# Gate and value of a feed-forward's ragged last tile in one product, and its high and low part stacked in rows

## The diff under test

The last tile's 42 gate and 42 value columns are copied to one block of 128 columns of weights (value in columns 0 to 41, gate in 64 to 105, zeros elsewhere), so that one product writes the value to partitions 0 to 41 of a bank and the gate to partitions 64 to 105 of the same bank. The hidden tile is made on partitions 64 to 105. ScalarE writes its high part to those rows of a new tile, and VectorE, in place of GpSimd, writes the low part to rows 0 to 41 of the same tile. The second matrix's last 42 rows stand twice in a new tile, so that one product of 106 rows adds high and low part together; the product with the matrix's low part takes the same rows. Nine small loads for each layer and three memsets at the start of the stage fill the new tiles.

```diff
+            def load_last(layer, weights):
+                for kt in range(KT):
+                    for half in range(2):
+                        at = to_w1 + (2 * kt + half) * FF + FF_FULL
+                        load(w1_last[:, :, kt, half * HEAD:half * HEAD + FF_LAST], weights[:, :, at:at + FF_LAST], ffn_in.sem)
+                to = slice(to_w2 + (FFT - 1) * DIM, to_w2 + FFT * DIM)
+                for rows in (slice(0, FF_LAST), slice(HEAD, LAST_ROWS)):
+                    load(w2_last[rows, :, :], weights[0:FF_LAST, :, to], ffn_in.sem)
+                load(last_cols[HEAD:LAST_ROWS, :], a["layer_cols"][layer, 0:FF_LAST, 11:18],
+                     ffn_in.sem)
...
             def feed_forward(n, layer, next_made):
...
-                for j in range(FFT):
-                    rows = P if j < FFT - 1 else FF_LAST
+                for j in range(FFT - 1):
...
+                now(pe, hidden_ready, n, FFT - 2)
+                up_product(LAST_BANK, lambda r, kt: w1_last[:, r, kt, :]).then_inc(both_done.sem, 1)
                 if next_made is not None:
                     now(pe, unit_ready, next_made, 3)
...
                 for ot in range(KT):
-                    for j in range(FFT):
-                        rows = P if j < FFT - 1 else FF_LAST
+                    for j in range(FFT - 1):
                         now(pe, hh_lo, n, j + 1)
-                        last = mm(ps[:, 6 + ot, :], w2[0:rows, HI, j, ot * P:(ot + 1) * P], hh[0:rows, LO, j, :],
-                                  start=False, stop=(j == FFT - 1))
+                        mm(ps[:, 6 + ot, :], w2[:, HI, j, ot * P:(ot + 1) * P], hh[:, LO, j, :], start=False, stop=False)
+
+                    now(pe, hh_hi, n)
+                    now(pe, last_lo, n)
+                    for r in (HI, LO):
+                        last = mm(ps[:, 6 + ot, :], w2_last[0:LAST_ROWS, r, ot * P:(ot + 1) * P], hh_last[0:LAST_ROWS, :],
+                                  start=False, stop=(r == LO))
                     last.then_inc(w2_done.sem, 1)
...
                 hidden_tile(n, 4)
-                hidden_tile(n, 5)
+                last_hidden_tile(n)
                 scale_unit(n + 1, 3)
+                last_low_part(n)
...
+            def last_hidden_tile(n):
+                j = FFT - 1
+                now(dve, both_done, n)
+                now(dve, ge_ready, n)
+                now(dve, hh_lo, n, j - 1)
+                v.scalar_tensor_tensor(hidden[HEAD:LAST_ROWS, j % 2, :], ps[0:FF_LAST, LAST_BANK, :], last_cols[HEAD:LAST_ROWS, 0:1],
+                                       ge[HEAD:LAST_ROWS, j % 2, :], ALU.add, ALU.mult).then_inc(hidden_ready.sem, 1)
+
+            def last_low_part(n):
+                now(dve, hh_hi, n)
+                v.tensor_tensor(hh_last[0:FF_LAST, :], hidden[HEAD:LAST_ROWS, (FFT - 1) % 2, :], hh_last[HEAD:LAST_ROWS, :],
+                                ALU.subtract).then_inc(last_lo.sem, 1)
...
-                split_hidden(FFT - 1)
+                j, rows = FFT - 1, slice(HEAD, LAST_ROWS)
+                now(act, both_done, n)
+                now(act, hidden_ready, n, j - 1)
+                f(ge[rows, j % 2, :], ps[rows, LAST_BANK, :], ACT.Gelu, bias=last_cols[rows, FFT:FFT + 1]).then_inc(ge_ready.sem, 1)
+                split_hidden(j - 1)
+                now(act, hidden_ready, n)
+                f(hh_last[rows, :], hidden[rows, j % 2, :], ACT.Copy).then_inc(hh_hi.sem, 1)
```

More of the change, by code:

```diff
@@ L42 @@
 FFT = -(-FF // P)
-FF_LAST = FF - (FFT - 1) * P
+FF_FULL = (FFT - 1) * P
+FF_LAST = FF - FF_FULL
 GATE_WEIGHTS = KT * HID + HID + HIDT * DIM
@@ L1104, in stage_windows @@
     EARLY = 4
+    LAST_BANK = 5
+    LAST_ROWS = HEAD + FF_LAST
     with ExitStack() as ctx:
@@ L1161, in stage_windows @@
         hidden = sb("hidden", [P, 2, CHUNK])
+        hh_last = sb("hh_last", [P, CHUNK], BF16)
+        w2_last = sb("w2_last", [P, 2, DIM], BF16)
+        last_cols = sb("last_cols", [P, FFT + 1])
+        w1_last = sb("w1_last", [P, 2, KT, P], BF16)
         with_cos = sb("with_cos", [P, TILE_SLOTS, CHUNK])
@@ L1177, in stage_windows @@
         wo_in = Signal(sem("wn_wo_in"), 16, credit=16)
-        ffn_in = Signal(sem("wn_ffn_in"), 16 * 2, credit=16)
+        ffn_in = Signal(sem("wn_ffn_in"), 16 * 9, credit=16 * 8)
         rope_in = Signal(sem("wn_rope_in"), 16 * 4)
@@ L1184, in stage_windows @@
         filled = sem("wn_filled")
-        edges_zero = sem("wn_edges_zero")
         shift_ready = signal("shift_ready", 3)
         made = sem("wn_made")
-        MASKS, COLUMNS, SPREAD = 3, 5, 6
+        EDGES, MASKS, COLUMNS, SPREAD = 5, 8, 10, 11
         q_col_negated = sem("wn_q_col_negated")
@@ L1226, in stage_windows @@
         normed_ready = signal("normed_ready", KT)
-        a_done = signal("a_done", FFT)
-        g_done = signal("g_done", FFT)
+        a_done = signal("a_done", FFT - 1)
+        g_done = signal("g_done", FFT - 1)
+        both_done = signal("both_done", 1)
         ge_ready = signal("ge_ready", FFT)
@@ L1231, in stage_windows @@
         hh_hi = signal("hh_hi", FFT)
-        hh_lo = signal("hh_lo", FFT)
+        hh_lo = signal("hh_lo", FFT - 1)
+        last_lo = signal("last_lo", 1)
         w2_done = signal("w2_done", KT)
@@ L1315, in _ @@
             exchange_halves(0)
+            sp.wait_ge(made, EDGES)
+            load_last(0, parts)
             with sp.Fori(1, CHUNKS) as n:
@@ L1333, in _ @@
             load(ff_cols[:, :], a["layer_cols"][1, :, 2:20], ffn_in.sem)
+            load_last(1, m["next_layer"])
             with sp.Fori(CHUNKS + 1, TURNS) as n:
@@ L1475, in feed_forward, with up_product @@
             def feed_forward(n, layer, next_made):
+                def up_product(bank, weights):
+                    for kt in range(KT):
+                        last = product_of_parts(nc, ps[:, bank, :], lambda r: weights(r, kt), lambda r: normed[:, r, kt, :],
+                                                start=(kt == 0), stop=(kt == KT - 1))
+                    return last
                 now(pe, normed_ready, n)
                 pe.wait_ge(ffn_in.sem, layer)
-                for j in range(FFT):
-                    rows = P if j < FFT - 1 else FF_LAST
+                for j in range(FFT - 1):
                     if j >= 2:
@@ L1495, in feed_forward @@
                             now(pe, hidden_ready, n, j - 1)
[L1496 to L1500, removed]
+                        at = first + j * P
+                        up_product(bank, lambda r, kt: w1[:, r, kt, at:at + P]).then_inc(done.sem, 1)
                     if j == 1 and next_made is not None:
                         spread_norms(next_made, 1)
+                now(pe, hidden_ready, n, FFT - 2)
+                up_product(LAST_BANK, lambda r, kt: w1_last[:, r, kt, :]).then_inc(both_done.sem, 1)
                 if next_made is not None:
                     now(pe, unit_ready, next_made, 3)
-                for j in range(FFT):
-                    rows = P if j < FFT - 1 else FF_LAST
+                for j in range(FFT - 1):
                     if j == 2 and next_made is not None:
-                        now(pe, ge_ready, n)
+                        now(pe, ge_ready, n, FFT - 1)
                         first_scores(next_made, 0)
@@ L1515, in feed_forward @@
                         for r in (HI, LO):
-                            mm(ps[:, 6 + ot, :], w2[0:rows, r, j, ot * P:(ot + 1) * P], hh[0:rows, HI, j, :],
+                            mm(ps[:, 6 + ot, :], w2[:, r, j, ot * P:(ot + 1) * P], hh[:, HI, j, :],
                                start=(j == 0 and r == HI), stop=False)
                 for ot in range(KT):
-                    for j in range(FFT):
-                        rows = P if j < FFT - 1 else FF_LAST
+                    for j in range(FFT - 1):
                         now(pe, hh_lo, n, j + 1)
-                        last = mm(ps[:, 6 + ot, :], w2[0:rows, HI, j, ot * P:(ot + 1) * P], hh[0:rows, LO, j, :],
-                                  start=False, stop=(j == FFT - 1))
+                        mm(ps[:, 6 + ot, :], w2[:, HI, j, ot * P:(ot + 1) * P], hh[:, LO, j, :], start=False, stop=False)
[4 more added lines that the diff above has]
+                                  start=False, stop=(r == LO))
                     last.then_inc(w2_done.sem, 1)
@@ L1752, in hidden_tile @@
                     now(dve, hh_lo, n, j - 1)
-                v.scalar_tensor_tensor(hidden[0:rows, j % 2, :], ps[0:rows, 4 + j % 2, :], ff_cols[0:rows, 4 + j:5 + j],
-                                       ge[0:rows, j % 2, :], ALU.add, ALU.mult).then_inc(hidden_ready.sem, 1)
+                v.scalar_tensor_tensor(hidden[:, j % 2, :], ps[:, 4 + j % 2, :], ff_cols[:, 4 + j:5 + j], ge[:, j % 2, :],
+                                       ALU.add, ALU.mult).then_inc(hidden_ready.sem, 1)
+            def last_hidden_tile(n):
[9 more added lines that the diff above has]
+                                ALU.subtract).then_inc(last_lo.sem, 1)
```

(30 more changed lines are left out.)

## What the kernel has to compute

```python
h = (h - mu) / jnp.sqrt(var + 1e-05) * lg + lb
h = h @ w1 + b1                      # 256 -> 2 * 682
a, g = jnp.split(h, 2, axis=-1)
h = a * jax.nn.gelu(g, approximate=False)
x = x + h @ w2 + b2                  # 682 -> 256
```

## Where the time went without the edit

| | |
|---|---|
| median of three runs | 1976.26 us |
| profiled execution, its time / its span | 1975.7 us / 1973.9 us |
| TensorE matmul busy | 1778.2 us (90%), 10296 instructions |
| VectorE busy | 1272.4 us (64%), 2786 instructions |
| ScalarE busy | 1120.8 us (57%), 2430 instructions |
| GpSimd busy | 588.2 us (30%), 799 instructions |
| mean granted TensorE clock | 0.959 |

### Its profile

The page is one execution under the profiler, slowest core; times in us unless marked ns, Lnnn a source line. Parts: engine busy times, 40 slices in busy tenths (PEclk is TensorE's granted clock), DMA queues, the critical chain, the costliest instruction groups (busy, mean ns, idle before and its releaser), DMA issues. The chain is left out here.

```text
span 1973.9 us, 33161 instructions
## 1 busy us (share of the span) xinstructions
PE 1778.2 (90%) x10296; PEld 930.0 (47%) x10296; DVE 1272.4 (64%) x2786; ACT 1120.8 (57%) x2430; POOL 588.2 (30%) x799
## 2 busy tenths in 40 slices
PE   3589999769999999999999999999999998668886
PEld 3444444344545545445454454554545545225555
DVE  7654554276585765857658577585675865238987
ACT  4733434455566655666656665666566655237774
POOL 1536757221322413314133141231422413100000
PEclk9889999879999999999999999999999999778998
DMA  3643132311121120211303212021120110211100
GB/s 102 180 124 98 49 97 67 92 44 44 22 64 28 35 50 14 64 41 23 95 17 103 45 22 64 15 49 43 21 64 21 43 43 1 68 43 54 64 22 33
DMA packets 74621, 106.76 MB, mean 54 GB/s; under 512 B 8512, under 2 KB 50240, under 8 KB 74304
## 3 DMA queue, kind: packets, MB, share of 16 engines
q1 hardware_dynamic: 74560, 106.01, 20.9%
HBM read 57.53 MB, written 14.90 MB: 37 GB/s over the span
## 5 line engine op out<-in xcount | busy, mean ns | idle before, releaser
L1863 ACT ACTIVATE norm_work<-masked,neg_top 128x256 f32<-128x256 f32 x512 | 254.5, 499 | 150.6 <-DVE neg_top L1683 82.5
L1963 POOL TENSOR_SCALAR norm_work<-norm_work,inv_sums 128x256 f32<-128x256 f32 x512 | 248.9, 499 | 275.8 <-DVE inv_sums L1691 275.8
L1972 POOL TENSOR_TENSOR wide<-hidden,wide 128x512 bf16<-128x512 f32 x96 | 126.1, 1320 | 580.5 <-ACT wide L1901 580.5
L1683 DVE CUSTOM_DVE_ANT_0 masked<-banks,mask 128x256 f32<-128x256 f32 x496 | 187.6, 418 | 55.0 <-PE banks L1400 54.6
L94 PE MATMUL banks<-oT,layer_parts 128*128 128x512 bf16 (+1 forms) x512 | 195.5, 382 | 6.3 <-DVE oT L1743 4.6
L95 PE MATMUL banks<-oT,layer_parts 128*128 128x512 bf16 (+1 forms) x512 | 194.7, 380 | 0.0
L96 PE MATMUL banks<-oT,layer_parts 128*128 128x512 bf16 (+1 forms) x512 | 194.6, 380 | 0.0
L1417 PE MATMUL banks<-ident,norm_work 128*128 128x128 f32 x1024 | 154.9, 283 | 25.2 <-ACT wide L1870 14.7
L1400 PE MATMUL banks<-kT,q_hat 64*128 64x256 f32 x1024 | 147.5, 408 | 6.2 <-DVE kT L1635 6.2
L1417 PEld LDWEIGHTS banks<-ident,norm_work 128*128 128x128 f32 x1024 | 109.5, 141 | 82.5 <-POOL norm_work L1963 45.2
L1433 PE MATMUL banks<-wide,V 128*64 128x128 f32 x2048 | 143.4, 280 | 0.0
(11 more groups left out here) (324 smaller groups left out, 3674.1 us busy)
## 6 DMA issues: line engine op xcount, KB each, us to landing
halves_swapped<-raw SPq DMA_DIRECT2D x256, 128.0 KB, 2.3
rope<-in_rope SPq DMA_DIRECT2D x64, 256.0 KB, 4.9
late<-in_weights SPq DMA_DIRECT2D x16, 523.0 KB, 5.2
next_layer<-late SPq DMA_DIRECT2D x16, 261.5 KB, 3.7
tk_x<-in_x SPq DMA_DIRECT2D x8, 512.0 KB, 4.1
layer_parts<-lags SPq DMA_DIRECT2D x8, 512.0 KB, 7.8
gate_branch<-ACC SPq DMA_DIRECT2D x8, 512.0 KB, 3.2
x_rows<-in_x SPq DMA_DIRECT2D x8, 512.0 KB, 4.0
```

Of the source, the lines that this page charges most:

```text
L1683: v.tensor_tensor_reduce(masked(u, e), ps[:, bank, at:at + 2 * WINDOW], mask_first[:, :] if first and w == 0 else mask[:, :], 1.0, -MASKED ...
L1863: f(probs[:, u % (DEEP + 1), e, :], masked(u, e), ACT.Exp, scale=-1.0, bias=neg_top[:, u % DEEP, e:e + 1], accum_out=sums[:, w, h:h + 1]). ...
L1963: g.tensor_scalar(probs[:, u % (DEEP + 1), e, :], probs[:, u % (DEEP + 1), e, :], inv_sums[:, w, 2 * p + e:2 * p + e + 1], 1.0, ALU.mult, ...
L1972: g.tensor_tensor(hh[0:rows, LO, j, :], hidden[0:rows, j % 2, :], hh[0:rows, HI, j, :], ALU.subtract)\
```

## Expected

The prediction took TensorE to bound the kernel, with VectorE second at the feed-forward's end. A gain of 1.4 us a turn, 22 us in all, less about 1 us for memsets, was given as 1954 us, range 1946 to 1966.

## Measured

Run time went down by 0.99%.

The changed kernel takes 1956.5 us (median of four runs, 1954.38 to 1960.29); the kernel before, beside it, takes 1976.38 us. The ratio is 0.9901, 95% interval 0.9882 to 0.992: 19.9 us faster, inside the forecast range and close to the forecast 1954 us. The profiled execution of the changed kernel took 1957.6 us.

The account below looks back on a forecast made before the run.

Parts of the forecast that it names:

- TensorE bounds the kernel where the change acts: In the sixteen turns TensorE is nearly always busy; its largest listed wait sums to 12.8 us over some twelve turns.
- Eight products of 0.218 us, 1.75 us a turn: Six up-stage and two down-stage products fewer on TensorE each turn: 28 us over sixteen turns if all stays on the path.
- The first mask gains 0.4 us behind the low part: On VectorE, scores come 1.3 us earlier but the 0.7 us low part goes between; the first mask gains about 0.4 us.
- 1.4 us a turn, 22 us in all: Gain taken for attention work after the first mask, between the mask's 0.4 us and TensorE's 1.75 us a turn.
- The rival, VectorE sets the pace and the low part adds 11 us: In early attention, shorter products only become waits and the 0.7 us low part adds 11 us: 1987 us; chance of slower 0.04.
- 1 us for the memsets at the start: At the start of the stage, the memsets pay back about 1 us of the gain.

## Looking back

### Why the prediction was right, and where its steps were off

The main cause of the 19.9 us is TensorE's shorter feed-forward. With the last tile's products put back in their old form, and all else of the change kept, the kernel took 1979.7 us beside 1974.7 us of the kernel before: nothing of the gain was left. That 1956.5 us came so close to the forecast 1954 us was in part luck: an inner turn (one of the fourteen between the first and the last) gave 0.97 us and not 1.4 us, and the last turn gave far more than was forecast for a turn.

**TensorE bounds the kernel where the change acts.** Right for the kernel before, where VectorE waited 1.10 us for the first scores, 0.20 us at the addition of the result and 0.49 us before the ninth mask of a turn. It no longer holds after the change: VectorE runs from the fifth hidden tile (value times Gelu of the gate) to the ninth mask of the next attention without a wait for TensorE, and TensorE waits 1.36 us a turn for VectorE's copy of the first transposes. That is the limit of the gain. Undoing only the up part (1957.9 us) or only the down part (1958.5 us) cost nothing that can be measured against 1956.5 us, and the inner turns stayed at 80.12 us beside 80.15 us, because TensorE took the time out of this wait. One reading on the way was off: TensorE's largest listed wait of before, 12.8 us from 560 to 1700 us, was taken as that of some twelve turns, but this stretch holds fourteen turns of 81.12 us; at 0.9 us a turn the argument stands.

**Eight products of 0.218 us, 1.75 us a turn.** Too small. Relative to the fifth hidden tile, TensorE reaches the next attention 11.18 us later before and 8.63 us later after, averaged over fourteen turns: 2.55 us less. The other 0.8 us are changes between products of 42 and of 128 channels. Their starts lie 0.31 us apart where equal ones lie 0.22 us apart (in the trace of before 899.65, 899.87, then 900.18 for the first full product); the old form had eight such changes a turn at the last tile, and the new form has none there. The Trainium skill, page "TensorEngine Tiling (Array Packing)", section "Key Properties", says that a change of the tiling mode drains TensorE. The trace agrees, if a product of 42 rows or columns counts as such a mode: about 0.1 us for each change, and none for the new products of 106 rows, which start 0.22 us behind products of 128 rows. No run took these gaps away by themselves.

**The first mask gains 0.4 us behind the low part.** The low part took 0.69 us as estimated, but the first mask stands 3.52 us behind the fifth hidden tile after the change and 3.62 us before: 0.1 us gained. What was missed: the last hidden tile and the key scaling behind it follow 0.77 and 0.78 us after the instruction before them, where the old ones followed after 0.66 us, so the key scaling starts 0.23 us later. The low part in turn starts 1.26 us behind the key scaling, where the mask started 1.14 us behind it in the kernel without the low part: another 0.12 us. The Trainium skill, page "VectorE: DVE Perf Modes", section "Two Vector instructions with no wait between them", says that an instruction whose operands start in another group of 32 partitions than the last ones read from or written to that memory is held until all earlier ones have finished. The trace agrees: the new hidden tile writes from partition 64, and its neighbours of 0.74 and 0.75 us no longer overlap with what follows. No run took this cost away by itself.

**1.4 us a turn, 22 us in all.** The mechanism was right and the term too large: turns 1 to 14 are 0.97 us shorter each, 13.5 us of the profiled executions' 18.1 us. The size is VectorE's account. From its fifth hidden tile to its ninth mask are 13.13 us before (899.73 to 912.86) and 12.17 us after (895.00 to 907.17). The first mask gains the 0.1 us above. From the first row of the result's addition to the copy behind it are 1.60 us before and 1.31 us after, and from this copy to the ninth mask 1.17 us and 0.59 us, for the waits of 0.20 and 0.49 us are gone. Together this is 0.97 us. The subtraction was about half of what was lost of TensorE's 2.55 us: without it (its contribution left out of the result) the inner turn was 0.80 us shorter, the kernel took 1947.22 us, 9.3 us less than the changed kernel, and TensorE's wait fell from 1.36 to 0.59 us.

The total came close all the same because the last turn gave 4.9 us (78.77 to 73.88 us from its first mask to the end of its addition). At its start VectorE has no tokens of a next chunk to shift, so its chain is shorter, and the ninth mask comes 7.00 us behind the first in place of 9.51 us: TensorE's whole 2.5 us show. Its own feed-forward at its end, with no next attention behind it, gives as much again: from the fifth hidden tile to the end of the addition are 11.85 us before and 9.39 us after. The rest of the profiled executions takes back 0.3 us. The sum itself had a small slip: 1976.3 us less 22 us plus 1 us is 1955 us, not 1954 us.

**The rival, VectorE sets the pace and the low part adds 11 us.** Half right. VectorE does set the pace after the change, but only after its own waits for TensorE were gone; with the products in their old form the low part fits into the old wait of 1.10 us and the turns grow by only 0.04 us.

**1 us for the memsets at the start.** The three take 0.27 us each, 0.8 us in sum, a size that the runs' spread does not resolve.

### What to carry to other kernels

When the engine that bounds a stage gets shorter by more than another engine waits for it, the gain is that other engine's waits, less the work that the change gives to it; read those waits before the sum is made, and put moved work where an idle engine can take it (no run here tried the subtraction on another engine). Cost the last turn by itself, for what fills the other engine's time in the inner turns may be missing there. Two halves of a change can each look worthless when undone alone, because either fits into the same slack; undo both, and compare starts in the trace to see that the old form is really back. Cost a row of products by starts, and look at the starts where its shape changes.

### What the runs showed of the hardware

- A change between products of 42 and 128 rows or columns costs about 0.1 us on TensorE: starts 0.31 us apart in place of 0.22 us. A change between 128 and 106 rows showed no such gap (0.22 us).
- Six gate and six value products of 42 columns, with outputs on partitions 64 to 105 and 0 to 41 of one bank, took 1.86 us, four of each half in pairs that start within about 0.03 us; with both outputs on partitions 0 to 41, in two banks, they took 2.70 us. The order in the program was all of one half before the other, and yet the second half's first product started beside the first half's third, so the overlap came without interleaving them by hand.
- A VectorE operation that writes from partition 64, between operations that start at partition 0, started 0.77 us after the one before, where its old form started after 0.66 us.
